# Self attention of a decoder layer: from batches of 100 tokens to tiles of 128 tokens

## The diff under test

Projections run over 25 tiles of 128 tokens, from an x that the host gives turned (`x_columns`). Turned q and k go to a ring of 300 columns, three batches; v goes by DMA from token order of the tile to three slots by batch. The squares of q and k are read from PSUM, and both norms are applied on VectorE as the product leaves PSUM. Three banks serve projections and turns, two the scores, two the turned probabilities and one the output. The order of units comes from `self_order`, and all is unrolled. The weights are staged whole, at the place of half of the output weights; so two of the output weights' four parts are loaded during this stage and two at the start of the next, with heads h placed at (h + 8) mod 16.

```diff
+SELF_W_AT = OUT_AT + OUT_BYTES // 2 - MODEL_TILES * (HEADS * HEAD_DIM + 2 * MODEL) * 4
 class OutWeights:
+    def place(h):
+        return (h + HEADS // 2) % HEADS
...
+    def load_first(self, sp):
+        self.load(sp, (0, 1))
+    def load_rest(self, sp):
+        self.load(sp, (2, 3))
...
+SELF_BATCHES = 3
+SELF_COLUMNS = SELF_BATCHES * SEQ
+def pieces_of(tile):
+    at, end = tile * P, (tile + 1) * P
+    while at < end:
+        batch = at // SEQ
+        stop = min(end, (batch + 1) * SEQ)
+        yield at - tile * P, stop - at, batch, at - batch * SEQ
+        at = stop
+def ring_parts(tile):
+    at = tile * P % SELF_COLUMNS
+    first = min(P, SELF_COLUMNS - at)
+    return [(0, first, at)] + ([(first, P - first, 0)] if first < P else [])
+def last_tile(batch):
+    return ((batch + 1) * SEQ - 1) // P
+def self_order():
...
+    tiles = [("x", 0)]
+    for T in range(TILES):
+        late = [("qT", T - 1, GROUPS - 1)] if T else []
+        tiles += [("k", T)] + late + [("v", T), ("q", T, 0), ("kT", T), ("q", T, 1), ("qT", T, 0)]
+        tiles += [("x", T + 1)] if T + 1 < TILES else []
+        tiles += [("q", T, 2), ("qT", T, 1), ("q", T, 3), ("qT", T, 2)]
+    tiles.append(("qT", TILES - 1, GROUPS - 1))
+    streams = {"tile": tiles, "s": [], "pT": [], "pv": []}
...
+        if kind in ("q", "k", "v", "qT", "kT") and len(banks) >= 3:
+            out.append(banks[-3])
+        if kind == "s":
+            b, g = rest
+            out += [("kT", last_tile(b)), ("qT", last_tile(b), g)]
...
+def self_attention(nc, ctx, tag, x_columns, weights, heads_out, consts, sems, prefetch):
...
+    BANKS = 3
+    order, _ = self_order()
...
+        def _(sp):
...
+            def spread_v(T, batches):
+                for first, rows, b, at in pieces_of(T):
+                    if b in batches:
+                        wait(sp, o_full, GROUPS * (b - SELF_BATCHES + 1))
+                        for tile, kept in ((v_hi, vb_hi), (v_lo, vb_lo)):
+                            sp.dma_start(f32(kept[at:at + rows, b % SELF_BATCHES, :]), f32(tile[first:first + rows, :])
+                                         ).then_inc(v_in[b % SELF_BATCHES], 16)
...
+        def _(pe):
+            for unit in order:
+                if kind in WORK_KINDS:
+                    b, uses = bank(unit)
+                    wait(pe, bank_free[b], uses)
+                    ps = work[b]
+                if kind in PROJECTED:
...
+                    for t in range(MODEL_TILES):
+                        last = three_products(pe, ps[:, :], (x_hi[:, T % 2, t, :], x_lo[:, T % 2, t, :]),
+                                              (w_hi[:, t, c0:c0 + GW], w_lo[:, t, c0:c0 + GW]),
+                                              t == 0, t == MODEL_TILES - 1)
+                    last.then_inc(work_full, 1)
...
+                elif kind == "s":
...
+                    for h in range(PER_GROUP):
+                        last = three_products(pe, scores[n % 2][0:SEQ, h * SEQ:(h + 1) * SEQ],
+                                              (q_hi[:, g, h, cols], q_lo[:, g, h, cols]),
+                                              (k_hi[:, g, cols], k_lo[:, g, cols]), True, True)
+                    last.then_inc(s_full, 1)
...
+        def _(act):
...
+                if kind in ("q", "k"):
+                    for h in range(PER_GROUP):
+                        last = act.activation(square[:, h * P:(h + 1) * P], work[bank(unit)[0]][:, h * P:(h + 1) * P], ACT.Square,
+                                              accum_out=sums[:, n % 2, h:h + 1])
...
+        def _(dve):
...
+                if kind in ("Q", "K"):
+                    dve.tensor_tensor(kept.rearrange("p (h d) -> p h d", h=PER_GROUP),
+                                      work[b][:, :].rearrange("p (h d) -> p h d", h=PER_GROUP),
+                                      norms[:, n % 2, :].unsqueeze(2).to_broadcast([P, PER_GROUP, P]),
+                                      ALU.mult).then_inc(bank_free[b], 1)
...
+        def _(pool):
...
+                if kind == "x":
+                    pool.tensor_tensor(x_lo[:, T % 2, :, :], x_raw[:, :, :], f32(x_hi[:, T % 2, :, :]),
+                                       ALU.subtract).then_inc(x_ready, 1)
...
 def output_norm_and_query(...)
             for c in range(CHUNKS):
                 load_heads(0, c)
+            weights.load_rest(sp)
             load_res(0)
...
-        attention(nc, ctx, "self", x, None, None, (wq, wk, wv), None, None, None, heads[0], consts, sems,
-                  self_out.load)
+        self_attention(nc, ctx, "self", x_columns, (wq, wk, wv), heads[0], consts, sems, self_out.load_first)
...
+    arrays["in_x_columns"] = np.ascontiguousarray(np.asarray(inputs["x"]).reshape(TOKENS, MODEL).T)
```

More of the change, by code:

```diff
@@ L111, with at @@
     PARTS = 4
+    @staticmethod
+    def place(h):
+        return (h + HEADS // 2) % HEADS
+    def at(self, h, count=1):
+        return slice(self.place(h), self.place(h) + count)
     def __init__(self, nc, ctx, tag, w_o):
@@ L116, in __init__, with load @@
         self.landed = [ctx.enter_context(nc.semaphore(f"{tag}_w_landed{n}")) for n in range(self.PARTS)]
-    def load(self, sp):
+    def load(self, sp, parts=range(PARTS)):
         step = HEADS // self.PARTS
-        for n in range(self.PARTS):
-            part = slice(n * step, (n + 1) * step)
-            sp.dma_start(self.raw[:, part, :], self.rows[:, part, :]).then_inc(self.landed[n], 16)
+        for n in parts:
+            sp.dma_start(self.raw[:, self.at(n * step, step), :], self.rows[:, n * step:(n + 1) * step, :]
+                         ).then_inc(self.landed[n], 16)
+    def load_first(self, sp):
+        self.load(sp, (0, 1))
+    def load_rest(self, sp):
+        self.load(sp, (2, 3))
 def psum(nc, scope, name, shape):
@@ L790, in attention, with last_tile_batch @@
     scope.close()
+SELF_BATCHES = 3
[11 more added lines that the diff above has]
+    return [(0, first, at)] + ([(first, P - first, 0)] if first < P else [])
+def last_tile_batch(tile):
+    return ((tile + 1) * P - 1) // SEQ
@@ new lines, in last_tile, with follow, keep, can_keep @@
+def last_tile(batch):
+    return ((batch + 1) * SEQ - 1) // P
+def self_order():
+    TILES = TOKENS // P
+    COST = {"q": 2.78, "k": 2.78, "v": 2.78, "qT": 0.46, "kT": 0.46, "s": 1.06, "pT": 0.37, "pv": 0.57}
+    free = dict.fromkeys(("PE", "ACT", "DVE", "POOL"), 0.0)
+    done, order, banks = {}, [], []
+    def follow(t, *steps):
+        for engine, cost in steps:
+            t = free[engine] = max(t, free[engine]) + cost
+        return t
+    tiles = [("x", 0)]
[6 more added lines that the diff above has]
+    streams = {"tile": tiles, "s": [], "pT": [], "pv": []}
+    for n in range(BATCH * GROUPS):
+        for kind in ("s", "pT", "pv"):
+            streams[kind].append((kind, n // GROUPS, n % GROUPS))
+    kept, queries = [], []
+    def keep():
+        t, name = kept.pop(0)
+        if name[0] == "Q":
+            t = max([t] + [done[("qT",) + before[1:]] for before in queries[-2:-1]])
+            queries.append(name)
+        order.append(name)
+        done[name] = follow(t, ("DVE", 0.75))
+    def can_keep():
+        return kept and (kept[0][1][0] == "K" or len(queries) < 2 or ("qT",) + queries[-2][1:] in done)
+    def needs(unit):
+        kind, rest = unit[0], unit[1:]
+        out = []
+        if kind in ("q", "k", "v"):
+            out.append(("x", rest[0]))
+        if kind in ("qT", "kT"):
+            out.append((kind[0].upper(),) + rest)
+            over = (P * (rest[0] + 1) - SELF_COLUMNS - 1) // SEQ
+            if over >= 0:
+                out += [("s", over, g) for g in ([rest[1]] if kind == "qT" else range(GROUPS))]
+        if kind == "v" and rest[0] > 0:
+            batch = last_tile_batch(rest[0] - 1)
+            if batch >= SELF_BATCHES:
+                out.append(("pv", batch - SELF_BATCHES, GROUPS - 1))
+        if kind in ("q", "k", "v", "qT", "kT") and len(banks) >= 3:
[3 more added lines that the diff above has]
+            out += [("kT", last_tile(b)), ("qT", last_tile(b), g)]
+            if 4 * b + g >= 2:
+                m = 4 * b + g - 2
+                out += [("e", m // 4, m % 4), ("pT", m // 4, m % 4)]
+        if kind == "pT":
+            out.append(("p",) + rest)
+            m = 4 * rest[0] + rest[1] - 2
+            if m >= 0:
+                out += [("pT", m // 4, m % 4), ("pv", m // 4, m % 4)]
+        if kind == "pv":
+            out += [("pT",) + rest, ("vb", last_tile(rest[0]))]
+            m = 4 * rest[0] + rest[1] - 1
+            if m >= 0:
+                out.append(("pv", m // 4, m % 4))
+        return out
+    def ready(unit):
+        times = [done.get(name) for name in needs(unit)]
+        return None if None in times else max(times, default=0.0)
+    def place(unit):
+        kind, rest = unit[0], unit[1:]
+        order.append(unit)
+        if kind == "x":
```

(48 more changed lines are left out.)

302 lines of the change are left out of this document (added).

## The computation

```python
q = jnp.einsum('btc,chd->bthd', x_q, Wq)      # 16 heads of 128
k = jnp.einsum('btc,chd->bthd', x_q, Wk)      # 4 heads, each used by 4 query heads
v = jnp.einsum('btc,chd->bthd', x_q, Wv)
q = _qk_norm(q)                               # a * rsqrt(mean(a^2) + 1e-6) by head
k = _qk_norm(k)
logits = jnp.einsum('bqhd,bkhd->bhqk', q, k) * scale
attn = jax.nn.softmax(logits, axis=-1)
out = jnp.einsum('bhqk,bkhd->bqhd', attn, v)
return out.reshape(B, Tq, -1) @ Wo            # done in the next stage of the kernel
```

## Baseline

| what | value |
|---|---|
| time, median of 3 runs | 3573.81 us (3571.95 to 3574.01) |
| the profiled execution: its own time | 3574.74 us |
| its span | 3572.9 us |
| TensorE busy | 3305.4 us (93%) |
| ScalarE, VectorE, GpSimd busy | 1943.7, 1883.7, 1678.0 us |
| last start of a projection in the self attention | 910.8 us |
| DMA | 357.34 MB, 100 GB/s over the span |

### Profiler output for the unedited kernel

The page is one execution under the profiler, slowest core; times in us unless marked ns, Lnnn a source line. Parts: engine busy times, 40 slices in busy tenths (PEclk is TensorE's granted clock), DMA queues, the critical chain, the costliest instruction groups (busy, mean ns, idle before and its releaser), DMA issues. The chain is left out here.

```text
span 3572.9 us, 64683 instructions
## 1 busy us (share of the span) xinstructions
PE 3305.4 (93%) x18183; PEld 2729.5 (76%) x18183; DVE 1883.7 (53%) x3536; ACT 1943.7 (54%) x6970; POOL 1678.0 (47%) x1975
## 2 busy tenths in 40 slices
PE   7999999999799999969999999999999989987990
PEld 5777777777678888858888888888888868866880
DVE  4333333333534444436776776777677755544436
ACT  6666666666534434336666666666666632214442
POOL 3454554555222222226676676667667612223442
PEclk9999999999899999989999999999999989988995
DMA  4111111111455454436333333333333255533338
GB/s 141 39 34 37 37 38 38 34 38 33 138 174 152 144 160 147 148 112 170 78 91 77 79 86 84 76 81 87 81 77 78 59 174 124 124 81 110 122 116 302
DMA packets 579238, 357.34 MB, mean 100 GB/s; under 512 B 303674, under 2 KB 535329, under 8 KB 578735
## 3 DMA queue, kind: packets, MB, share of 16 engines
q1 hardware_dynamic: 561134, 312.77, 31.7%
q0 software_dynamic: 10784, 29.95, 2.6%
q10 hardware_dynamic: 7200, 13.11, 1.0%
HBM read 215.95 MB, written 139.79 MB: 100 GB/s over the span
## 5 line engine op out<-in xcount | busy, mean ns | idle before, releaser
L786 POOL TENSOR_TENSOR cross_p<-cross_p,cross_inv_sum 100x722 f32<-100x722 f32 x256 | 356.4, 1392 | 20.1
L53 PE MATMUL cross_work<-cross_w_hi,cross_c_hi 128*128 128x512 f32 (+1 forms) x768 | 315.3, 411 | 21.5 <-DVE cross_w_lo L692 21.5
L645 ACT ACTIVATE cross_p<-cross_p,cross_neg_max 100x361 f32<-100x361 f32 x512 | 300.5, 591 | 58.3 <-DVE cross_neg_max L740 58.3
L783 POOL TENSOR_TENSOR cross_inv_sum<-cross_row_sum,neg_one 100x2 f32<-100x2 f32 x256 | 178.7, 698 | 312.1 <-ACT cross_p L645 312.1
L53 PE MATMUL self_work<-self_w_hi,self_x_hi 128*100 128x512 f32 x768 | 312.0, 406 | 10.2 <-ACT self_w_hi L603 5.8
L55 PE MATMUL self_work<-self_w_hi,self_x_lo 128*100 128x512 f32 x768 | 305.3, 397 | 0.0
L54 PE MATMUL self_work<-self_w_lo,self_x_hi 128*100 128x512 f32 x768 | 304.5, 396 | 0.0
L55 PE MATMUL cross_work<-cross_w_hi,cross_c_lo 128*128 128x512 f32 (+1 forms) x768 | 303.7, 395 | 0.0
L54 PE MATMUL cross_work<-cross_w_lo,cross_c_hi 128*128 128x512 f32 (+1 forms) x768 | 302.3, 394 | 0.0
L748 DVE TENSOR_TENSOR cross_pT_lo<-cross_turn,cross_pT_hi 128x400 fp32r<-128x400 f32 (+1 forms) x384 | 216.3, 570 | 131.5 <-ACT cross_pT_hi L659 122.1
L958 ACT ACTIVATE self_out_square<-self_out_q_tok 128x128 f32<-128x128 f32 x400 | 118.9, 298 | 295.4 <-DVE self_out_q_tok L1099 295.4
(11 more groups left out here) (264 smaller groups left out, 10177.7 us busy)
## 6 DMA issues: line engine op xcount, KB each, us to landing
heads<-self_o SPq DMA_DIRECT2D x128, 200.0 KB, 2.4
self_out_h_raw<-heads SPq DMA_DIRECT2D x100, 256.0 KB, 4.0
queries_hi<-self_out_qT_hi SPq DMA_DIRECT2D x100, 256.0 KB, 2.3
queries_lo<-self_out_qT_lo SPq DMA_DIRECT2D x100, 256.0 KB, 2.8
cross_q_hi<-queries_hi SPq DMA_DIRECT2D x128, 200.0 KB
cross_q_lo<-queries_lo SPq DMA_DIRECT2D x128, 200.0 KB
heads<-cross_o SPq DMA_DIRECT2D x128, 200.0 KB, 2.6
cross_out_h_raw<-heads SPq DMA_DIRECT2D x100, 256.0 KB, 5.6
```

The costliest lines, as they stand in the source:

```text
L53: pe.matmul(out, sh, mh, start=first, stop=False)
L645: last = act.activation(p_sb[0:SEQ, g % P_BUFS, h, :], p_sb[0:SEQ, g % P_BUFS, h, :], ACT.Exp, bias=neg_max[0:SEQ, g % P_BUFS, h:h + 1], a ...
L783: pool.tensor_tensor(inv_sum[0:SEQ, g % P_BUFS, here], row_sum[0:SEQ, g % P_BUFS, here], neg_one[0:SEQ, 0:len(heads)], ALU.pow).then_inc(i ...
L786: pool.tensor_tensor(p_sb[0:SEQ, g % P_BUFS, here, :], p_sb[0:SEQ, g % P_BUFS, here, :], inv_sum[0:SEQ, g % P_BUFS, here].unsqueeze(2).to_ ...
```

## On the chip

New time over old: 0.958, so faster.

| | before | after |
|---|---|---|
| median | 3573.91 us (3571.95 to 3576.1, 4 runs) | 3424.07 us (3423.09 to 3424.88, 4 runs) |
| ratio, with 95% interval | | 0.958 [0.9564, 0.9597] |
| profiled span | 3572.9 us | 3423.0 us |
| first start of a projection in the self attention | 12.04 us | 11.67 us |
| last start of a projection in it | 910.78 us | 728.43 us |

The kernel became 149.8 us faster. The change of each interval between two milestones says where. Up to the last projection 182.4 us were won. The drain behind it took 40.3 us instead of 15.0, so 25.3 came back. The way to the first query product took 41.8 us instead of 35.8 (6.0 back). Everything later differs by about 1 us.

What follows compares the result with a forecast made beforehand. The prediction took TensorE to bound the self attention. Savings of 117 and 11 us (-128) and 7, 8 and 22 us given back (+37) made -91, about 3480 us, 8 times in 10 between 3438 and 3525.

Steps and rivals of the forecast that it cites:

- fewer projection matmuls: Self attention projections on TensorE: 1,800 instead of 3 x 768, so 504 fewer at 0.232 us, taking away 117 us.
- the turns of x: Self attention on TensorE: the 128 turns of x vanish, four holding it 0.33 us, so 11 us more is saved.
- the drain: End of self attention: the last tile completes batches 30 and 31 together, four or five attention units overlap little, +8 us.
- idle time from longer-held banks: Self attention projections: a bank stays taken some 3.3 us after the product, three in rotation; 0.9 us a tile, +22 us.
- the small pieces: Self attention on TensorE: nothing counted for fewer, wider turns of q and k; scores, turned probabilities, products with v keep 128 units.
- The late weights: Start of the next stage: two of four output weight parts, 2 MB, are fetched there, about +7 us.
- The strongest way to the other side: Self attention: each of 125 normalised products holds TensorE up 1.2 us instead of 0.2, 150 us in all, ending near 3610 us.

## Looking back

### Why the prediction was wrong

The forecast was 3480 us, 3438 to 3525; measured were 3424.07 us. The direction and the main mechanism, fewer projection matmuls, were right. Two steps failed, both on the way to the last projection: an idle time of 22 us was added that did not come, and nothing was counted for the smaller pieces of TensorE's work beside the turns of x, though the new order shortened them too. A third term, the drain, was too small by 17 us and hid part of the miss.

**The main cause, fewer projection matmuls: right.** The forecast took 504 matmuls away at 0.232 us, 117 us. TensorE's time on projections, from start to start, fell from 553.0 to 436.7 us, 116.3. A run of the new kernel with tiles of 100 tokens, and so with all 2304 matmuls, spent 552.9 us on them and took 3523.48 us: the wider tile brings 99 us net of the 150, the longer drain it causes already taken off. The Trainium skill's page "TensorE: Matmul & The Clock Gate", section "LDWEIGHTS (loading the stationary operand)", says that a weight load grows with the number of columns. The trace agrees: 188 ns for 128 columns against 164 ns for 100 in the run with tiles of 100. It cost nothing that can be seen, as the matmuls over these loads still start 0.23 us apart.

**First failed step: idle time from longer-held banks, +22 us forecast, none measured.** The forecast reasoned that a PSUM bank now stays taken while squares, root and scaling run, with three banks instead of four, and gave 0.9 us a tile to that. The hold was there, even longer than the 3.3 us forecast. Here is one product of q in the kernel after, its last matmul, first square, root and scaling:

```profile
311.40 0.39 PE L55 MATMUL self_work<-self_w_hi,self_x_lo 128*128 128x512 f32 x1
...
311.83 0.28 ACT L1213 ACTIVATE self_square<-self_work 128x128 f32<-128x128 f32 x1 [1.79 <-PE self_work L55]
...
313.33 1.01 POOL L1316 TENSOR_TENSOR self_norms<-self_shifted,neg_half 128x4 f32<-128x4 f32 x1
...
315.04 0.68 DVE L1279 TENSOR_TENSOR self_q_tok<-self_work,self_norms 128x512 f32<-128x512 f32 x1
```

The bank came free 3.9 us after the product, and 3.4 to 5.2 us (median 4.8) after it for the normalised products between 200 and 400 us. Yet TensorE was busy for 200.00 us of 200, twice, at full clock, and waited once, 0.7 us, between 60 and 728 us. The order of units puts other work behind each such chain. That the gapless run hangs on the order was shown by taking the order away: with the first unit placed whose predecessors stand, whatever the time, the same work took 4577.93 us, with 341 us of waits for scaled probabilities between 100 and 1700 us alone and a granted clock of 0.67 between 400 and 1600. Even there no wait for a bank shows among TensorE's waits in that stretch.

**Second failed step, and the largest miss: the small pieces.** The forecast counted 11 us for the turns of x and nothing for turns of q and k, scores, turned probabilities and products with v, since their units are the same. TensorE's time on everything but projections, up to the last projection, fell by 66 us, of which about 9 only moved into the drain. With tiles held at 100 tokens the rest of the change was still worth 52 us (3575.08 to 3523.48). By TensorE's time to the last projection, 24 us came from the turns of q, 6 from those of k, 9 from those of x, 11 from scores, 8 from products with v and 2 from turned probabilities; about 3 us went back in a drain of 18.3 us instead of 15.0, and 4 in the stretch behind it. Before, the four turns of k stood singly between other work, and the first turned probabilities of a batch waited behind turns of q:

```profile
504.71 0.25 PE L525 MATMUL self_work<-ident,self_k_tok 100*128 100x100 f32 x1
504.89 0.56 PE L519 MATMUL self_work<-ident,self_q_tok 100*128 100x100 f32 x4
505.70 0.55 PE L555 MATMUL self_turn<-ident,self_p 100*100 100x100 f32 x4 [0.24 <-POOL self_p L786]
```

The reader can see it in this timeline of the kernel before: 0.81 us from four turns of q to the next work, where four such turns otherwise give way after 0.34 to 0.45. The trace of the kernel before also allows an estimate. Projections ran from 12.04 to 910.78 us, 28.1 us a batch. By the distances of starts in that trace, 72 projection matmuls at 0.232 us, 48 score products at 0.088, 12 products with v at 0.187 and 40 turns at 0.0825 sum to 26.4 us. The difference, 1.7 us a batch or 54 us in all, is slack; the new order with tiles of 100 spent 26.2 us a batch. The busy times (301.05 of 305 us) hid that slack, since the matmuls' durations overlap. Unrolling the old kernel's loop alone brought 9 us, and a single bank for turned probabilities in the new kernel took 3423.21 us, so the second such bank brings none of it. Some 9 us of the 52 are the turns of x that are gone. How the rest, some 30 us, divides between order, grouping of turns and norms moved to VectorE was not tried.

**The drain: +8 us forecast, +25 measured.** The forecast saw that the last tile completes two batches, and counted four or five units. Behind the last projection stood eight products with v, seven of them behind the last turn of q, and in the middle of the drain a unit took 5.4 us: TensorE ran turn, wait of 1.46 us, product, scores in a chain, at a granted clock of 0.50. With the next scores moved ahead of the product a unit took 3.7 us and the kernel 3416.18 us, 7.9 less. The run with tiles of 100 tokens had a drain of 18.3 us, which ties the other 22 us to the wider tile.

**The late weights: +7 us forecast, +6 measured.** The stretch from the last product with v to the first query product grew from 35.8 to 41.8 us. Fetching the same 2 MB behind the last projection instead gave 3419.83 us, 4.2 less.

Together: -182 to the last projection, +25 and +6 and about 1 behind it, 150 us. The forecast had -128 + 22 there, -106, and +15 behind it.

**The strongest way to the other side** was a hold-up of 1.2 us for each normalised product, 3610 us. It did not come with the new order. Nor is it what the careless order of 4577.93 us did: of TensorE's waits between 100 and 1700 us only 5.1 us were for normalised products, against 341 for scaled probabilities and 130 for turned q.

### What to carry to other kernels

Where TensorE is full and each stationary tile passes the same moving columns, count matmuls by tiles: filling 128 stationary columns instead of 100 saved 116.3 us here, where the count says 117. Before giving a new order a price for stalls, divide the old stage's length by its batches and compare it with the sum of unit distances (28.1 against 26.4 us here), since that difference is slack that a new order may win. A bank that is held for longer costs nothing by itself: ask whether the order has other work to put behind it. And check the end of the stage, where a wide tile completes several batches at once: here that drain took 40.3 us, most of it at a granted clock of 0.50. A second PSUM bank for turned probabilities brought nothing here.

### What the runs showed of the hardware

- The granted clock did not follow TensorE's idle time alone. In the drain of the kernel after the change it fell at about 733 us, after waits of 1.4 and 0.5 us, to 0.50, the level of 1.2 GHz, and was back at 1.00, 2.4 GHz, only in the next stage. In the run with scores moved ahead of products it stayed at 0.50 from 740 to 756 us, in which scores, turns and products of 400 columns followed each other without a gap. Between 200 and 600 us of the kernel after it was 1.00 throughout.
- A unit of attention (12 score products, four turns, three products with v) took 1.9 us of TensorE's time between projections at full clock. In the drain, at 0.50, it took 5.4 us from product to product: 1.46 us of wait and 4.0 us of work.
- Loads of 128 stationary columns (188 ns) instead of 100 (164 ns) left the distance of 512-column matmuls at 0.23 us.
